# TensorE multiplies the exponentials with the values four pieces in a row instead of two

## The diff under test

In the loop of TensorE the multiplications with the values run in one step out of four, for four pieces in a row, instead of in one step out of two, for two. The last piece of a group is multiplied in the same step as before, the first two of it two steps later. Nothing changes on the other engines, nor in the number of buffers.

```diff
+TOGETHER = 4
+
...
             turn(*piece(st - TURN))
         if piece(st + SCORES):
             scores(*piece(st + SCORES))
-        if piece(st - WEIGH) and (st - WEIGH) % 2:
-            weigh(*piece(st - WEIGH - 1))
-            weigh(*piece(st - WEIGH))
+        if piece(st - WEIGH) and (st - WEIGH) % TOGETHER == TOGETHER - 1:
+            for m in range(st - WEIGH - TOGETHER + 1, st - WEIGH + 1):
+                weigh(*piece(m))
         if piece(st - FOLD) and (st - FOLD) % 8 == 0:
             fold_out((st - FOLD) // 8)
         advance(ffn, st, LAGS["pe"])
```

## What the kernel has to compute

```python
q = _yat_dense(inputs_q, wq, bq, aq).reshape(B, S, H, Dh)    # B=1, S=4096, H=16, Dh=16
k = _yat_dense(inputs_q, wk, bk, ak).reshape(B, S, H, Dh)
v = _yat_dense(inputs_q, wv, bv, av).reshape(B, S, H, Dh)
attn = jnp.einsum('bqhd,bkhd->bhqk', q, k)
sq = attn * attn
nsum = (qn + kn).transpose(0, 2, 1)[..., None]               # the squared norms of q and of k
w = sq / (nsum - 2.0 * sq + EPS)
w = jax.nn.softmax(w, axis=-1)
out = jnp.einsum('bhqk,bkhd->bqhd', w, v).reshape(B, S, D)
return out @ wo + bo
...
x = x + _L0_attn_ref(xn, ...) + _L0_ffn_ref(xn, ...)         # xn = layernorm(x)
```

## The kernel as it stood

| | before |
|---|---|
| median of 3 runs, us | 1274.33 (1273.55 to 1353.38) |
| profiled execution, us | 1271.69, span of its slowest core 1270.0 |
| TensorE busy, us (share of span) | 1112.0 (88%) |
| GpSimd | 1070.4 (84%) |
| VectorE | 1018.4 (80%) |
| ScalarE | 976.2 (77%) |
| matmuls with the values (L910) | 4096 records, 165.7 us, median of one 273 ns |
| transposes (L892) | 2048 records, 323.6 us |
| chain that ended last | TensorE 55%, GpSimd 15%, ScalarE 15%, VectorE 6%, issue 7% |

### Profiler output for the unedited kernel

How to read it: one execution, slowest core, us unless ns; L and a number is a source line. 1 busy time by engine, 2 the same in 40 slices (tenths; PEclk the granted TensorE clock), 3 DMA queues, 4 the chain that set the end, 5 groups by cost and what they waited for, 6 DMA issues and landing times.

```text
span 1270.0 us, 26769 instructions; the slowest of 8 cores (1265.6 to 1270.0 us)
## 1 busy us (share of the span) xinstructions
PE 1112.0 (88%) x9520; PEld 721.9 (57%) x9520; DVE 1018.4 (80%) x1594; ACT 976.2 (77%) x2051; POOL 1070.4 (84%) x1194
## 2 busy tenths in 40 slices
PE   5777547789999999999898899989899999999887
PEld 3344303456656666666576566556566666666665
DVE  5989918779888788787796797978888887977882
ACT  3788757578887888878787888887789878878752
POOL 5688959999998898997979969899998988989911
PEclk9888857899999999999999999999999999999998
DMA  7655752020202010111112031302010201010002
GB/s 212 184 131 125 161 116 63 1 54 11 53 7 63 7 36 28 31 29 29 42 27 88 9 80 45 90 1 64 4 50 11 60 10 53 7 54 7 1 2 67
DMA packets 88761, 67.16 MB, mean 53 GB/s; under 512 B 54366, under 2 KB 77364, under 8 KB 88628
## 3 DMA queue, kind: packets, MB, share of 16 engines
q1 hardware_dynamic: 88628, 65.45, 20.1%
HBM read 45.89 MB, written 19.53 MB: 52 GB/s over the span
## 4 chain that ended last, share of the span: by engine, by line
PE 55%; POOL 15%; ACT 15%; issue 7%; DVE 6%; DMA 1%; SPq 1%; POOLq 0%; ACTq 0%; DVEq 0%
PE rotating_ps L892 13%; PE out_ps L910 8%; PE rotating_ps L877 6%; PE rotating_ps L896 6%; ACT weights_T L966 5%; PE second_ps L1526 4%; PE second_ps L1396 4%; PE second_ps L1485 3%; ACT weights L949 3%; POOL pair L1105 2%; PE second_ps L1569 2%; ACT f_sim L1658 2%; POOL weights L1095 2%; PE second_ps L1462 2%; PE second_ps L1503 1%
## 5 line engine op out<-in xcount | busy, mean ns | idle before, releaser
L966 ACT ACTIVATE weights_T<-rotating_ps 128x512 f32<-128x512 f32 x512 | 313.5, 613 | 144.1 <-PE rotating_ps L896 135.7
L949 ACT ACTIVATE weights<-rotating_ps,score_unit 128x512 f32<-128x512 f32 x512 | 360.0, 709 | 12.3 <-PE rotating_ps L877 12.3
L892 PE MATMUL rotating_ps<-ident,weights 128*128 128x128 f32 x2048 | 323.6, 281 | 24.8 <-ACT weights_T L966 21.1
L1105 POOL TENSOR_TENSOR pair<-weights 128x1024 f32<-128x1024 f32 x128 | 302.7, 2365 | 1.5 <-ACT weights L956 1.5
L892 PEld LDWEIGHTS rotating_ps<-ident,weights 128*128 128x128 f32 x2048 | 234.2, 143 | 108.9 <-ACT weights_T L966 39.4
L1004 DVE RECIPROCAL inverse_ps<-oct 128x256 f32<-128x256 f32 x128 | 224.7, 1756 | 50.7 <-POOL oct L1117 50.7
L1030 DVE CUSTOM_DVE_ANT_1 weights<-weights,inverse_ps,row_top 128x1024 f32<-128x1024 f32 x192 | 244.9, 1276 | 13.7
L877 PE MATMUL rotating_ps<-k_stack,q_stack 128*128 128x512 bf16 x512 | 200.8, 396 | 56.5 <-DMA k_stack<-scratch_kstack 30.9
L1095 POOL TENSOR_SCALAR weights<-weights 128x1536 f32<-128x1536 f32 x128 | 189.1, 1477 | 22.4 <-ACT weights L949 11.7
L896 PE MATMUL rotating_ps<-top_row,minus_ones 128*128 128x512 bf16 x512 | 195.4, 382 | 0.0
L1020 DVE TENSOR_TENSOR inverse_ps<-inverse_ps,pair 128x512 f32<-128x512 f32 x256 | 171.4, 693 | 1.6
(11 more groups left out here) (226 smaller groups left out, 1712.5 us busy)
## 6 DMA issues: line engine op xcount, KB each, us to landing
k_stack<-scratch_kstack SPq DMA_DIRECT2D x128, 96.0 KB, 2.3
scratch_values<-values SPq DMA_DIRECT2D x16, 512.0 KB, 4.5
head_values<-scratch_values SPq DMA_DIRECT2D x16, 512.0 KB, 3.6
scratch_kstack<-part SPq DMA_DIRECT2D x48, 128.0 KB
x_tiles<-in_x SPq DMA_DIRECT2D x8, 512.0 KB, 9.4
k_stack<-scratch_kstack SPq DMA_DIRECT2D x64, 64.0 KB, 3.2
f_wqkv<-in_wqkv SPq DMA_DIRECT2D x4, 768.0 KB, 7.1
f_w<-in_w SPq DMA_DIRECT2D x4, 682.0 KB
```

The costliest lines, as they stand in the source:

```text
L892: pe.matmul(out[:, j * P:(j + 1) * P], score_piece(t, 8 * n + g)[:, j * P:(j + 1) * P], const["ident"][:, :], start=(j == 0), stop=False, ...
L949: act.activation(score_piece(t, 8 * n + j), bank(("S", 8 * n + j))[:, :], ACT.Square, scale=keep["unit"][:, tile, h:h + 1]).then_inc(s["em ...
L966: act.activation(pt[m % NPT][:, :], bank(("T", m))[:, :], ACT.Exp).then_inc(s["emptied"], 1)
L1105: pool.tensor_tensor(p2[k % NPROD][:, :], d[:, 0:Q2], d[:, Q2:HALF], ALU.mult).then_inc(s["pairs"], 1)
```

## Forecast, written ahead of the run

TensorE was taken to set most of the pace, with 55% of the chain that ended last. Halving the visits saves 128 x 0.28 = 36 us, of which 20 pass: 1274 - 20 = 1254 us, between 1236 and 1272.

## Timing with the edit

Run time went up by 0.6%.

The kernel after took 1281.41 us (median of 5 runs, 1279.37 to 1284.29) against 1273.55 us of the kernel before: ratio 1.006, 95% interval 1.0031 to 1.0088. It is slower by some 8 us, where 20 us faster was forecast.

A forecast was written before the change was run, and what follows sets the result against it.

The forecast's parts named there:

- what a switch costs: TensorE, around each visit to the values: 0.11 us to enter, 0.17 to leave; 128 x 0.28 = 36 us saved.
- the share that reaches the end: End of the kernel: TensorE's 55% of the chain that ended last passes, 36 x 0.55 = 20 us.
- the buffers: TensorE's loop: six buffers of transposed pieces still suffice in program order; sums are taken out in the same step.
- The strongest way to the other side: Visits of four, about 1.0 us: ScalarE runs dry; 51 us lost against 36 gained, 1289 us; slower by over 2%: 0.07.

## Looking back

### Why the prediction was wrong

**The measured outcome and its cause.** The kernel became 0.6% slower (1281.41 against 1273.55 us), though TensorE's matmuls with the values shrank from 165.7 to 140.6 us of busy time. Gathering visits of two in every second step into visits of four in every fourth did two opposite things: it saved half of the switches between these column blocks and full-size work, and it left three steps in four without a visit (a visit is one stretch of multiplications with the values). A kernel that cuts each visit of four into two again, one ahead of the transposes of its step and one behind the scores, prices both. It was 22 us slower than the change, which is about what the switches are worth, and 29 us slower (ratio 1.023) than the kernel before, which has as many visits but in one step of two. The place is the larger, and is the main cause.

**Why the place costs that much.** TensorE and ScalarE are coupled by three rotating PSUM banks, used in turn. A step uses two of them, and two steps of each eight use a third: step 3 at its start, for the row of tops that is subtracted from the transposed pieces, and step 7 at its end, for the fold, which adds up the four column blocks of a finished row of tiles. The transposes behind such a use need the bank of the transposes just before it, and ScalarE must have emptied that; the transposes of the step after the row of tops need the row's own bank emptied. Visits need no rotating bank, so they are work that TensorE can do meanwhile. The kernel before had a visit in both steps, the change in neither. TensorE's idle time, averaged over the cores, grew by 28 us, from 82.3 to 110.3, and it grew there: from 0.5 to 12.8 us before the fold, from 4.3 to 16.1 before the transposes behind it, and from 6.0 to 10.3 before those behind step 3. Right behind the row of tops it was 17.2 us in both kernels, for no visit had stood there. With the schedule shifted so that visits of four fall into steps 3 and 7, they took 1268.12 us against 1279.75 us for visits of two in the same shifted schedule: there the same change gains about 1%. So a visit of four is not in itself what made the kernel slower; where it stood was.

**Nearly right: what a switch costs.** The prediction took 0.28 us a visit from the starts of matmuls: 0.11 us to enter, 0.17 to leave. Over all cores the medians show 0.309 us from the scores to a visit instead of 0.216 to the next transposes, and visits of 0.575 and 1.012 us: two more pieces take 0.437 us, so 0.575 - 0.437 = 0.14 us are for leaving, 0.09 for entering. That is 0.23 us a visit, 128 x 0.23 = 30 us against 36 forecast. The Trainium skill, TensorEngine Tiling (Array Packing), section Key Properties, says that going from one tiling mode to another drains TensorE. The trace agrees: the values run as 128x32 column blocks between 128x128 work, and the full-size transposes behind them start 0.14 us later than the blocks' own spacing accounts for.

**Wrong: the share that reaches the end.** The prediction said that TensorE's 55% of the chain that ended last is the share that passes: 20 of 36 us, 1254 us. This is the step that failed. The chain's share describes the schedule as it stood; it holds no account of waits that the new schedule makes, and the forecast had no term for them. With the visits kept in the same steps 22 us did pass, so the 20 us were near for the switches alone, but the new place cost 29 us, which took them and 8 more.

**Wrong by omission: the buffers.** The prediction said that six buffers of transposed pieces still suffice and that the sums are taken out in the same step. Both hold, and neither was where the wait came up. The three rotating banks were the resource to count, step by step, with the visits as they would stand.

**The strongest way to the other side** was named as a long visit behind which ScalarE runs dry and holds TensorE back, at 0.4 us a visit, 1289 us, with a chance of 7% for slower by over 2%. The direction was that of the result, and ScalarE with the three banks was the right place to look, but the length was blamed where mainly the place mattered; the place cost 29 / 128 = 0.23 us a visit. The range, 1236 to 1272 us, was too low and held no result without gain.

**What stays open.** In the shifted schedule fours gained 12 us, and the switches alone would have given 22. The remaining 10 us may be due to work that comes in lumps, or to waits in other steps (TensorE's idle time still grew by 5 us there); no run parts these. The shift also moves the taking out of the sums, the transposes of a row's first piece and the lead of the scores. That is the same in both of its kernels, but whether one of these, and not the cover alone, lets the visits of four do better there was not tested. With the fold alone moved behind a visit, the kernel was still at 1.0025: about 4 us of the loss went, far less than the 24 us of idle time that had come up around the fold, as new waits took their place. So that the visits left the steps with a third bank is where the idle time appeared, but how much of the 29 us each step holds is not known. The row of tops was never moved by itself: moving it one step earlier together with the fold cost the kernel before 10 us, with both third uses then side by side. Giving the visits of four the steps 3 and 7 without the shift would need eight buffers of transposed pieces, and wasn't tried.

### What to carry to other kernels

Work that needs no shared buffer is also cover for the waits on that buffer: before gathering it into fewer, longer stretches, list the steps that take an extra buffer, and see whether the gathered work still stands between that use and the work around it. A saving on the busiest engine, read from its share of the chain, holds only at an unchanged place (here 22 of 30 us passed); price the place by a kernel that keeps the old number of visits in the new steps. Removing the one wait that shows most may give little, as the next one comes up behind it (4 us here). If the steps don't match, shift the schedule, and compare both forms under the same shift, because the shift has a price of its own (0.6% here).

### What was not expected of the hardware

About three quarters of the cost of a switch on TensorE's own timeline, 0.23 us, showed up at the end of a kernel in which the chain gave TensorE 55%: 22 us of the 30 us that 128 visits held, 0.17 us each. Short gaps before the fold (0.4 us at most from 260 to 1230 us) and before the transposes behind it added 24 us of idle time to TensorE, about as much as these switches.
